# A rope slot more, a second buffer for q's low part, a later ternary and single weight staging in the projection of a cross-attention block

## The chip, the cores and the metric

The kernel runs on one core of one Trainium2 chip. The metric is the device time of one execution in microseconds. The kernel before has a median of 2295.37 us over 3 runs (2290.17 to 2295.42).

## The reference

The block is a gated cross-attention followed by a gated feed-forward, on x of 32 x 112 x 512 and a context of 32 x 375 x 128. Cut to what matters:

```python
x = x + tanh(g_xattn) * xattn(layernorm(x), ctx)
x = x + tanh(g_ffn) * ffn(layernorm(x), w1, w2)

def xattn(hidden_q, kv_c):                       # 16 heads
    q_hk  = (hidden_q @ Wq.T).reshape(B, S, 16, 128)
    q_big = rope(einsum('bshk,hkq->bshq', q_hk, w_kc_q))     # 384 wide
    q_r   = einsum('bshq,hqr->bhsr', q_big, W_qr)            # 64 wide
    k_r   = einsum('bld,hdr->bhlr', rope(kv_c), W_kr)
    attn  = softmax(einsum('bhsr,bhlr->bhsl', q_r, k_r))
    ...                                          # values, w_kc_kv, Wo

def weight_quant(w):                             # for w1 and w2
    scale = clip(mean(abs(w), -1), 1e-5)
    return clip(round(w / scale), -1, 1), scale  # ternary weights
```

## The kernel before

The program has three blocks that run one after the other: `project`, `attend`, `ffn`. The change lies in `project` alone. It normalises and transposes x, computes for each head the query, its widened form, its rope and its narrow form, absorbs W_kr into that and stores the result ("absorbed") for the attention. Beside that it makes ternary feed-forward weights and the product Wvo.

The rows of x are in 8 groups of 4 batches (448 columns). A unit is one head and one group, 128 in all: the first 16 units (PAIRED = 16) are heads 0 and 1 taken by turns over the groups as x is being prepared, then heads 2 to 15 take 8 units each. Every matmul in full precision is three passes over a high and a low part (`three`). One unit v goes:

- TensorE, `project_unit`: 12 matmuls (lines 403 to 405) from xT and WqT into PSUM bank 6.
- ScalarE, line 541: copies bank 6 to `q_high` (two buffers). VectorE, line 708: the rest into `q_low` (one buffer), after which bank 6 is free (`qT_ready`).
- TensorE, `enlarge`, one unit later: 9 matmuls into three of five PSUM banks, ends with `big_made`.
- VectorE, `rotate`: three cosine products (line 666) into the slot `rope[v % RS]` and the sine products (lines 669 and 672) into `rope_sin`. GpSimd, line 397: three adds.
- TensorE, `absorb`, once for each two units: 12 matmuls of half width (line 469) from two rope slots into bank 7, ends with `q_r_made`. ScalarE copies it (line 557), and four matmuls (line 421) and two copies give the absorbed form of both units.

All engines work in the order that the loop over units u gives: TensorE has projection u, a fill of the spare bank, enlarge u - 1, a fill, in even u the absorption of units u - 4 and u - 3, a fill. The fills are the transposes of x (line 416, only before unit 14), the last matmuls of the absorbed form (line 421, even units), Wvo (line 426; its low part is VectorE's line 616; every seventh unit or so, odd ones) and the transposes of the ternary weights (line 430, the units with g = 5 and 7 of a head). VectorE has in unit u: a read of the spare bank, q_low of u, statistics of x (before unit 12), the ternary, the rotation of u - 1, a read, `invert` of x's statistics.

A weight job lasts the eight units of one head, from head 2 on, eight jobs. In its step 0 ScalarE takes four absolute sums (line 568, into the scratch `junk`), in step 1 VectorE makes scales, in steps 2 to 5 GpSimd compares (line 393, `low`) and VectorE compares and subtracts (line 653, `tern`).

The waits that matter here:

```python
                if u >= 1:
                    dve.wait_ge(big_made, u)          # q_low has one buffer
            if v >= RS:
                dve.wait_ge(q_r_made, (v - RS) // 2 + 1)   # rope slot read
            if v >= 1:
                dve.wait_ge(summed, 3 * v - 2)        # rope_sin[0] added
```

The weights of a head come as fp32 into `wq_in` and `kc_in` (two buffers each) by SyncE's loads, and GpSimd splits them into high and low parts (`split_wq`, `split_kc`; lines 361 to 372) in the second and third unit of the head before. SyncE's queue is in order too: after the start its loads stand between the stores of the absorbed form, each of which waits for its copy.

Of the kernel before, what the change touches and what calls it, by code (L numbers as in the profile page):

```python
# [14 lines left out]
P = 128  # L15
# [19 lines left out]
EPS = 1e-5  # L35
MAGIC = 12582912.0
HR = 3
RS = 3
JOBS, W2JOBS = 8, 4
X_STEPS, W_STEPS = 8, 3  # L40

# [62 lines left out]
def project(nc, t, s, ident, gate_x, bank):  # L104
# [5 lines left out]
    def sem(name):  # L110
# [5 lines left out]
    xT = sb("xT", [P, 2, KT, NG, GT], F32R)  # L116
    cos_q, sin_q = sb("cos_q_sb", [P, 3, S]), sb("sin_q_sb", [P, 3, S])
    q_high = sb("q_high", [P, 2, GT], F32R)
    q_low = sb("q_low", [P, GT], F32R)
    rope = sb("rope", [P, RS, 3, GT])  # L120
    q_r = sb("q_r", [P, GT])
    rope_sin = sb("rope_sin", [P, 3, GT])
    absorbed = sb("absorbed", [P, 2, GT])
    wq_in = sb("wq_in", [P, 2, KT, K])
    kc_in = sb("kc_in", [P, 2, 3, P])
    kv_in = sb("kv_in", [P, DC])
    woT = sb("woT", [P, DM])
    wvo = sb("wvo_parts", [P, 2, DM], F32R)
# [10 lines left out]
    low = shared[:, HID + HID // 2:HID + HID // 2 + DM].bitcast(BF16).rearrange("p (i c) -> p i c", i=2)  # L139
    stage0 = shared[:, HID + HID // 2 + DM:2 * HID].bitcast(BF16)  # L140
    stage1 = sb("w_stage", [P, HID // 2], BF16)
    junk = sb("w_junk", [P, DM], BF16)
    total = sb("w_total", [P, 5])
    scale = sb("w_scale", [P, 3, 4])
    scale_out = sb("w_scale_out", [P, 4])
# [2 lines left out]
    x_got = [sem(f"x_got{i}") for i in range(2 * GB)]  # L148
    x_measured, x_step, x_rooted, normed, x_high = (
        sem("x_measured"), sem("x_step"), sem("x_rooted"), sem("x_normed"), sem("x_high"))  # L150
    wq_got, kc_got = [sem("wq_got0"), sem("wq_got1")], [sem("kc_got0"), sem("kc_got1")]
# [69 lines left out]
    def _(sp):  # L221
# [3 lines left out]
            sp.dma_start(rows[:, g % 2, b, :], t["x"][g * GB + b]).then_inc(x_got[g % 2 * GB + b], 16)  # L225

        def load_wq(h):
            if h >= 2:
                sp.wait_ge(wq_done, h - 1)
            sp.dma_start(wq_in[:, h % 2, :, :], t["WqT"][h]).then_inc(wq_got[h % 2], 16)  # L230

        def load_kc(h):
            if h >= 2:
                sp.wait_ge(kc_done, h - 1)
            sp.dma_start(kc_in[:, h % 2, :, :], t["Wkq"][h]).then_inc(kc_got[h % 2], 16)

        def load_r(h):
            if h >= HR:
# [74 lines left out]
            load_x(0, b)  # L313
        load_wq(0)
        load_kc(0)
        load_wq(1)
        for b in range(GB):
            load_x(1, b)
        load_kc(1)
        for h in range(HR):  # L320
            load_r(h)
# [5 lines left out]
        sp.dma_start(gate_f[:, :], t["g_ffn"].rearrange("(a b) -> a b", a=1).to_broadcast((P, 1))).then_inc(table_in, 16)  # L327
        for b in range(GB):
            load_x(2, b)
        for h in range(2, 4):  # L330
            load_wq(h)
            load_kc(h)
        for u in range(NU + 5):
            job, step = job_at(u)
            after_use(u, 0)
            after_use(u, 1)
            if PAIRED <= u < NU and units[u][1] == 4 and units[u][0] + 2 < H:
                load_kc(units[u][0] + 2)
                load_wq(units[u][0] + 2)
            after_use(u, 2)  # L340
            if u == PAIRED - 2:
                load_w(0)
            if job is not None:
                if step == 3:
                    store_scale(job)
                if step == 6 and job + 1 < JOBS:
                    load_w(job + 1)
# [6 lines left out]
    @block.gpsimd  # L354
    def _(pool):
        def split_kc(h):
            high, low_part = Wkq[:, h % HR, 0, :, :], Wkq[:, h % HR, 1, :, :]
            pool.wait_ge(kc_got[h % 2], (h // 2 + 1) * 16)
            if h >= HR:
                pool.wait_ge(big_made, last_unit(h - HR) + 1)  # L360
            nc.gpsimd.tensor_copy(high, kc_in[:, h % 2, :, :]).then_inc(kc_high, 1)
            pool.wait_ge(kc_high, h + 1)
            nc.gpsimd.tensor_tensor(low_part, kc_in[:, h % 2, :, :], high.bitcast(F32), ALU.subtract).then_inc(kc_done, 1)

        def split_wq(h):
            high, low_part = WqT[:, h % HR, 0, :, :], WqT[:, h % HR, 1, :, :]
            pool.wait_ge(wq_got[h % 2], (h // 2 + 1) * 16)
            if h >= HR:
                pool.wait_ge(q_made, last_unit(h - HR) + 1)
            nc.gpsimd.tensor_copy(high, wq_in[:, h % 2, :, :]).then_inc(wq_high, 1)  # L370
            pool.wait_ge(wq_high, h + 1)
            nc.gpsimd.tensor_tensor(low_part, wq_in[:, h % 2, :, :], high.bitcast(F32), ALU.subtract).then_inc(wq_done, 1)

        for h in range(2):
            split_wq(h)
            split_kc(h)
        for u in range(1, NU + 1):
            job, step = job_at(u)
            if u == NG:
                split_kc(2)  # L380
            if u == NG + 2:
                split_wq(2)
            if u > PAIRED and u < NU and units[u][1] == 2 and units[u][0] + 1 < H:
                split_wq(units[u][0] + 1)
            if u > PAIRED and u < NU and units[u][1] == 1 and units[u][0] + 1 < H:
                split_kc(units[u][0] + 1)
            if job is not None and 2 <= step < 6:
                i = step - 2
                pool.wait_ge(w_step, W_STEPS * (job + 1))
                if 4 * job + i >= 2:  # L390
                    pool.wait_ge(w_tern, 4 * job + i - 1)
                c = 0 if job < W2JOBS else i
                nc.gpsimd.tensor_scalar(low[:, i % 2, :], w_in[:, i, :], scale[:, 2, c:c + 1], None, ALU.is_lt).then_inc(w_low, 1)
            v = u - 1
            for m, j in enumerate(ORDER):
                pool.wait_ge(part_done, v * 3 + (m + 1))
                nc.gpsimd.tensor_tensor(rope[:, v % RS, j, :], rope[:, v % RS, j, :], rope_sin[:, j, :], ALU.add).then_inc(summed, 1)  # L397

    @block.tensor
    def _(pe):  # L400
# [48 lines left out]
        def enlarge(v):  # L449
            h, g = units[v]  # L450
            pe.wait_ge(kc_done, h + 1)
            pe.wait_ge(qT_ready, v + 1)
            for j in range(3):
                past = 3 * v + j - 5
                if past >= 0:
                    pe.wait_ge(part_done, past // 3 * 3 + (3 if past % 3 == 1 else 2))
                mm = three(big(v, j), Wkq[:, h % HR, 0, j, :], Wkq[:, h % HR, 1, j, :],
                           q_high[:, v % 2, :], q_low[:, :], True, True)
            mm.then_inc(big_made, 1)

        def absorb(p):
# [26 lines left out]
    def _(act):  # L488
# [46 lines left out]
        for u in range(NU + 5):  # L535
# [27 lines left out]
            if job is not None and step == 0:  # L563
                act.wait_ge(w_got, 16 * (job + 1))
                for i in range(4):
                    if 4 * job + i >= 1:
                        act.wait_ge(w_totalled, 4 * job + i)
                    nc.scalar.activation(junk[:, :], w_in[:, i, :], ACT.Abs, accum_out=total[:, i:i + 1]).then_inc(w_totalled, 1)

    @block.vector  # L570
    def _(dve):
# [129 lines left out]
        for u in range(NU + 5):  # L701
            job, step = job_at(u)
            spare(u, 0)
            if u < NU:
                dve.wait_ge(q_high_ready, u + 1)
                if u >= 1:
                    dve.wait_ge(big_made, u)
                nc.vector.tensor_tensor(q_low[:, :], bank[:, 6, 0:GT], q_high[:, u % 2, :].bitcast(F32), ALU.subtract).then_inc(qT_ready, 1)  # L708
            spare(u, 1)
            if u + 4 < PAIRED and u % 2 == 0:  # L710
                for b in range(GB):
                    measure(u // 2 + 2, b)
            if u + 4 < PAIRED and u % 2 == 1:
                aggregate(u // 2 + 2)
            if job is not None and 2 <= step < 6:
                ternary(job, step - 2)
            if job is not None and step == 1:
                weight_scale(job)
            if 1 <= u <= NU:
                rotate(u - 1)  # L720
            spare(u, 2)
            if u + 4 < PAIRED and u % 2 == 1:
                invert(u // 2 + 2)
# [774 lines left out]
```

## Time and profile before

| | |
|---|---|
| median of 3 runs | 2295.37 us (2290.17 to 2295.42) |
| the profiled execution | 2292.46 us, span 2290.7 us |
| mean granted TensorE clock | 0.974 |
| busy over the span | TensorE 92%, VectorE 69%, ScalarE 49%, GpSimd 73% |
| first instruction of `attend` | 985.4 us |

The span is the time from the first to the last profiled instruction. Times in the rows are counted from the span's start. "PE" is TensorE, "PEld" its weight loads (beside the matmuls), "DVE" VectorE, "ACT" ScalarE, "POOL" GpSimd, "SP" SyncE; a q behind an engine is its queue, which issues and waits. L403 is line 403 of the kernel. In a timeline a row gives start and duration in us, then engine, line, operation, output<-inputs, shapes and count, and in brackets how long the engine was idle before it and what ended that. In a row by line, the durations are smallest, median and largest in ns. The clock is the granted share of TensorE's full speed. Busy times of matmuls overlap a little, so 100% is reached by back-to-back matmuls.

### The profile page before, as it was taken

The numbers are of one execution on the slowest core, as the hardware profiler recorded it, in microseconds if no ns is written. First come the engines' busy times: TensorE is split into PE (matmuls) and PEld (weight loads), VectorE is DVE, ScalarE is ACT, GpSimd is POOL, SyncE is SP. The second block draws the span as 40 slices with busy tenths as digits, with TensorE's granted clock in tenths as the row PEclk, the third lists the DMA queues.
The fourth block names the chain that finished last, engine by engine and source line by source line (L and its number), as shares of the span: only waits on it lengthen the run. The fifth ranks groups of instructions, "written<-read, shape, count | busy, mean of one in ns | idle before, by whom it ended". The sixth has DMA issues, their size and how long they took to land. (4 is left out here: it accounts for less than half of the span.)

```text
span 2290.7 us, 34717 instructions
## 1 busy us (share of the span) xinstructions
PE 2108.4 (92%) x11120; PEld 1634.4 (71%) x11120; DVE 1573.4 (69%) x3435; ACT 1129.0 (49%) x2623; POOL 1669.9 (73%) x1400
## 2 busy tenths in 40 slices
PE   5779999999999999947999999999999999979998
PEld 4556666666666666637998899988998999955554
DVE  6776777777676666635666666666666666659886
ACT  3332222222222111235666666666666666649996
POOL 2336666666655555457888988998988988839998
PEclk8899999999999999969999999999999999989999
DMA  4112222332222111172111121121121111111121
GB/s 134 53 38 84 86 96 88 88 86 78 86 71 73 59 59 48 50 259 91 52 51 45 51 58 50 50 57 44 49 58 49 50 50 46 43 51 38 65 65 51
DMA packets 146181, 154.68 MB, mean 68 GB/s; under 512 B 85562, under 2 KB 116820, under 8 KB 145108
## 3 DMA queue, kind: packets, MB, share of 16 engines
q1 hardware_dynamic: 143892, 144.09, 20.6%
q0 software_dynamic: 2112, 8.39, 1.0%
q8 instruction: 92, 1.51, 0.3%
q14 instruction: 85, 0.70, 0.1%
HBM read 95.81 MB, written 56.63 MB: 67 GB/s over the span
## 5 line engine op out<-in xcount | busy, mean ns | idle before, releaser
L397 POOL TENSOR_TENSOR rope<-rope,rope_sin 128x448 f32<-128x448 f32 x384 | 435.9, 1150 | 429.3 <-DVE rope_sin L669 355.2
L912 POOL TENSOR_SCALAR probs<-probs,r_sum 112x375 f32<-112x375 f32 x512 | 631.1, 1241 | 112.3 <-DVE r_sum L1096 112.1
L1090 DVE TENSOR_REDUCE neg_max<-bank 112x1 f32<-112x375 f32 x512 | 278.2, 543 | 161.5 <-PE bank L960 159.7
L1049 ACT CAST pT<-bank 125x336 fp32r<-125x336 f32 x512 | 225.7, 441 | 240.1 <-PE bank L968 239.5
L1101 DVE TENSOR_TENSOR pT<-bank,pT 125x336 fp32r<-125x336 f32 x512 | 256.0, 500 | 102.0 <-ACT pT L1049 97.9
L1041 ACT ACTIVATE probs<-bank,neg_max 112x375 f32<-112x375 f32 x512 | 297.7, 581 | 44.6 <-DVE neg_max L1090 30.4
L666 DVE TENSOR_TENSOR rope<-bank,cos_q_sb 128x448 f32<-128x448 f32 x384 | 236.0, 614 | 73.9 <-PE bank L469 73.8
L403 PE MATMUL bank<-xT,WqT 128*128 128x448 f32 x512 | 204.6, 400 | 60.7 <-DVE q_low L708 50.2
L541 ACT CAST q_high<-bank 128x448 fp32r<-128x448 f32 x128 | 68.1, 532 | 376.8 <-PE bank L405 376.8
L968 PE MATMUL bank<-ident,probs 112*125 112x112 f32 x1536 | 248.2, 270 | 2.1 <-DVE pT L1101 2.1
L968 PEld LDWEIGHTS bank<-ident,probs 112*125 112x125 f32 x1536 | 242.3, 190 | 4.5 <-POOL probs L912 3.8
L958 PE MATMUL bank<-kvT_parts,q_parts 128*112 128x376 f32 x512 | 184.6, 361 | 27.8 <-POOL q_parts L907 27.8
L994 PE MATMUL bank<-Wvo,ctx_ring 128*128 128x512 f32 x448 | 196.9, 439 | 1.6 <-DVE x_rows L1115 1.5
L404 PE MATMUL bank<-xT,WqT 128*128 128x448 f32 x512 | 192.0, 375 | 0.0
L405 PE MATMUL bank<-xT,WqT 128*128 128x448 f32 x512 | 192.0, 375 | 0.0
L403 PEld LDWEIGHTS bank<-xT,WqT 128*128 128x128 f32 x512 | 99.0, 193 | 125.2 <-issue 97.3
L996 PE MATMUL bank<-Wvo,ctx_ring 128*128 128x512 f32 x448 | 177.2, 396 | 0.0
L995 PE MATMUL bank<-Wvo,ctx_ring 128*128 128x512 f32 x448 | 176.6, 394 | 0.0
L960 PE MATMUL bank<-kvT_parts,q_parts 128*112 128x376 f32 x512 | 173.4, 339 | 0.0
L959 PE MATMUL bank<-kvT_parts,q_parts 128*112 128x376 f32 x512 | 172.9, 338 | 0.0
L469 PE MATMUL bank<-rope,Wr 128*64 128x448 f32 x768 | 163.9, 562 | 1.7 <-POOL rope L397 1.7
L1263 POOL TENSOR_SCALAR hid_q<-hid 128x1024 bf16<-128x1024 f32 x56 | 155.5, 2816 | 9.0 <-ACT hid L1370 8.8
(135 smaller groups left out, 4769.2 us busy)
## 6 DMA issues: line engine op xcount, KB each, us to landing
absorbed_scratch<-absorbed SPq DMA_DIRECT2D x128, 224.0 KB, 2.1
QC<-absorbed_scratch SPq DMA_DIRECT2D x128, 224.0 KB, 2.7
rows_then_weights<-in_L_ffn_w SPq DMA_DIRECT2D x8, 1024.0 KB, 5.5
wvo_scratch<-wvo_parts SPq DMA_DIRECT2D x16, 512.0 KB, 2.8
Wvo<-wvo_scratch POOLq DMA_DIRECT2D x4, 2048.0 KB, 18.0
rows_then_weights<-in_x SPq DMA_DIRECT2D x32, 224.0 KB, 2.6
x_rows<-in_x SPq DMA_DIRECT2D x28, 256.0 KB, 4.5
x_scratch<-x_rows SPq DMA_DIRECT2D x28, 256.0 KB, 2.1
```

The costliest lines, as they stand in the source:

```text
L397: nc.gpsimd.tensor_tensor(rope[:, v % RS, j, :], rope[:, v % RS, j, :], rope_sin[:, j, :], ALU.add).then_inc(summed, 1)
L403: nc.tensor.matmul(out, a_high, b_high, start=start, stop=False)
L404: nc.tensor.matmul(out, a_high, b_low, start=False, stop=False)
L405: return nc.tensor.matmul(out, a_low, b_high, start=False, stop=stop)
L666: return nc.vector.tensor_tensor(seen(r[:, j, :]), seen(big(v, j)), table(cos_q, j), ALU.mult)
L912: nc.gpsimd.tensor_scalar(probs[:, m % PR, :], probs[:, m % PR, :], r_sum[:, 1, m % CH:m % CH + 1], None, ALU.mult).then_inc(scaled, 1)
L968: mm = nc.tensor.transpose(probs_out(m)[:, j, :], probs[:, m % PR, j * LP:(j + 1) * LP], ident[0:S, 0:S])
L994: nc.tensor.matmul(out_rows, high, w["Wvo"][:, h, 0, :], start=(h == 0), stop=False)
L1041: nc.scalar.activation(probs[:, m % PR, :], score_in(m), ACT.Exp, bias=neg_max[:, m % CH:m % CH + 1], accum_out=r_sum[:, 0, m % CH:m % CH ...
L1049: nc.scalar.copy(pT[:, n % 2, 0, :, u, :], probs_out(m)).then_inc(p_high, 1)
L1090: nc.vector.tensor_reduce(neg_max[:, m % CH:m % CH + 1], score_in(m), AX.X, ALU.max, negate=True).then_inc(maxed, 1)
L1101: nc.vector.tensor_tensor(pT[:, n % 2, 1, :, u, :], probs_out(m), pT[:, n % 2, 0, :, u, :].bitcast(F32), ALU.subtract).then_inc(p_low, 1)
```

## The change

Six edits, all in `project`:

- the rope slots go from three to four (`RS`), so that `rotate` waits for the absorption one pair earlier in odd units;
- `q_low` has two buffers, and its wait on `big_made` looks one unit further back;
- VectorE does the ternary of a unit behind the rotation and no longer ahead of it;
- `wq_in` and `kc_in` have one buffer each; a load waits until the head before has been split;
- the loads of heads 1 and 3 and the order of the two loads within a head move in SyncE's queue;
- ScalarE's absolute sums write their elementwise result into `low` and not into `junk`, which is gone.

```diff
-RS = 3
+RS = 4
-    q_low = sb("q_low", [P, GT], F32R)
+    q_low = sb("q_low", [P, 2, GT], F32R)
-    wq_in = sb("wq_in", [P, 2, KT, K])
-    kc_in = sb("kc_in", [P, 2, 3, P])
+    wq_in = sb("wq_in", [P, KT, K])
+    kc_in = sb("kc_in", [P, 3, P])
-    junk = sb("w_junk", [P, DM], BF16)
         def load_wq(h):
-            if h >= 2:
-                sp.wait_ge(wq_done, h - 1)
-            sp.dma_start(wq_in[:, h % 2, :, :], t["WqT"][h]).then_inc(wq_got[h % 2], 16)
+            if h >= 1:
+                sp.wait_ge(wq_done, h)
+            sp.dma_start(wq_in[:, :, :], t["WqT"][h]).then_inc(wq_got, 16)
...
         load_kc(0)
-        load_wq(1)
         for b in range(GB):
             load_x(1, b)
+        load_wq(1)
         load_kc(1)
...
         for b in range(GB):
             load_x(2, b)
-        for h in range(2, 4):
-            load_wq(h)
-            load_kc(h)
+        load_wq(2)
+        load_kc(2)
...
             if PAIRED <= u < NU and units[u][1] == 4 and units[u][0] + 2 < H:
+                load_wq(units[u][0] + 2)
                 load_kc(units[u][0] + 2)
-                load_wq(units[u][0] + 2)
+            if u == PAIRED - 1:
+                load_wq(3)
+                load_kc(3)
...
                 mm = three(big(v, j), Wkq[:, h % HR, 0, j, :], Wkq[:, h % HR, 1, j, :],
-                           q_high[:, v % 2, :], q_low[:, :], True, True)
+                           q_high[:, v % 2, :], q_low[:, v % 2, :], True, True)
...
-                    nc.scalar.activation(junk[:, :], w_in[:, i, :], ACT.Abs, ...)
+                    nc.scalar.activation(low[:, 0, :], w_in[:, i, :], ACT.Abs, ...)
...
                 dve.wait_ge(q_high_ready, u + 1)
-                if u >= 1:
-                    dve.wait_ge(big_made, u)
-                nc.vector.tensor_tensor(q_low[:, :], bank[:, 6, 0:GT], q_high[:, u % 2, :]...)
+                if u >= 2:
+                    dve.wait_ge(big_made, u - 1)
+                nc.vector.tensor_tensor(q_low[:, u % 2, :], bank[:, 6, 0:GT], q_high[:, u % 2, :]...)
...
-            if job is not None and 2 <= step < 6:
-                ternary(job, step - 2)
             if job is not None and step == 1:
                 weight_scale(job)
             if 1 <= u <= NU:
                 rotate(u - 1)
+            if job is not None and 2 <= step < 6:
+                ternary(job, step - 2)
```

`load_kc` changes as `load_wq` does, and `split_wq` and `split_kc` read the single buffers.

## Rows read from the trace of the kernel before

**Rows 1.** Windows of three stretches: busy PE, PEld, DVE, ACT, POOL; granted clock; DMA.

```profile
17.00:178.00 161.00, 122.16 (x531) 88.65 (x531) 115.62 (x249) 54.79 (x98) 50.14 (x46) 0.87 0.19 59
178.00:640.00 462.00, 427.00 (x2004) 293.49 (x2004) 328.29 (x592) 124.89 (x251) 294.20 (x257) 0.99 0.28 86
640.00:967.00 327.00, 306.77 (x1408) 211.99 (x1408) 223.29 (x391) 65.88 (x127) 179.97 (x164) 1.00 0.16 59
```

**Rows 2.** Line 541 in two windows: count, durations in ns, first and last start.

```profile
L541 ACT CAST q_high<-bank x65: 515/533/535, 181.4 to 642.8; 128x448 fp32r<-128x448 f32 x65
...
L541 ACT CAST q_high<-bank x48: 532/533/534, 642.8 to 964.5; 128x448 fp32r<-128x448 f32 x48
```

**Rows 3.** Chain of waits, 640 to 967 us: total, times, longest.

```profile
PE bank L403 <- DVE q_low L708: 20.6, 24, 0.9
```

**Rows 4.** Timelines of one pair of units: start, duration, engine, work, idle before.

```profile
839.36 0.47 PE L403 MATMUL bank<-xT,WqT 128*128 128x448 f32 x1
...
843.32 0.36 PE L404 MATMUL bank<-q_low,Wkq 128*128 128x448 f32 x1
843.52 0.36 PE L405 MATMUL bank<-q_high,Wkq 128*128 128x448 f32 x1
...
842.10 0.53 ACT L541 CAST q_high<-bank 128x448 fp32r<-128x448 f32 x1 [2.09 <-PE bank L405]
...
843.99 0.62 DVE L708 TENSOR_TENSOR q_low<-bank,q_high 128x448 fp32r<-128x448 f32 x1 [0.42 <-PE bank L405]
...
844.76 0.44 PE L403 MATMUL bank<-xT,WqT 128*128 128x448 f32 x1 [0.88 <-DVE q_low L708]
...
852.78 0.47 PE L403 MATMUL bank<-xT,WqT 128*128 128x448 f32 x1
...
852.97 0.62 DVE L666 TENSOR_TENSOR rope<-bank,cos_q_sb 128x448 f32<-128x448 f32 x1 [1.79 <-PE bank L469]
```

**Rows 5.** Timelines of GpSimd and VectorE around one comparison and its ternary.

```profile
330.06 1.57 POOL L393 TENSOR_SCALAR rows_then_weights<-rows_then_weights,w_scale 128x512 bf16<-128x512 f32 x1
...
337.53 1.57 POOL L393 TENSOR_SCALAR rows_then_weights<-rows_then_weights,w_scale 128x512 bf16<-128x512 f32 x1
...
331.66 0.75 DVE L653 SCALAR_TENSOR_TENSOR rows_then_weights<-rows_then_weights,w_scale 128x512 bf16<-128x512 f32 x1 [2.14 <-POOL rows_then_weights L393]
```

**Rows 6.** Timelines of ScalarE, TensorE and VectorE in three other odd units.

```profile
302.75 0.63 ACT L568 ACTIVATE w_junk<-rows_then_weights 128x512 bf16<-128x512 f32 x1
...
305.65 0.52 ACT L541 CAST q_high<-bank 128x448 fp32r<-128x448 f32 x1
...
351.16 0.44 PE L403 MATMUL bank<-xT,WqT 128*128 128x448 f32 x1 [0.42 <-DVE q_low L708]
...
830.57 0.62 DVE L708 TENSOR_TENSOR q_low<-bank,q_high 128x448 fp32r<-128x448 f32 x1 [0.55 <-PE bank L405]
```

**Rows 7.** Waits before 178 us, and VectorE's timeline at the end.

```profile
DVE rope L666 <- PE bank L469: 4.8, 5, 1.8
...
972.58 0.62 DVE L666 TENSOR_TENSOR rope<-bank,cos_q_sb 128x448 f32<-128x448 f32 x1 [1.65 <-PE bank L469]
```

**Rows 8.** Timelines of SyncE's loads and of GpSimd at the start.

```profile
6.77 0.64 SPq L235 DMA_DIRECT2D kc_in<-in_Wkq  x1
...
11.26 0.43 SPq L327 DMA_DIRECT2D gate_f<-in_g_ffn  x1
...
10.53 0.99 POOL L363 TENSOR_TENSOR Wkq<-kc_in,Wkq 128x384 fp32r<-128x384 f32 x1
```

**Rows 9.** DMA issues by line: count, KB each, us to landing.

```profile
gate_f<-in_g_ffn SPq DMA_DIRECT2D x1, 0.5 KB, 6.3
```

**Rows 10.** Timelines of VectorE and GpSimd after a rotation at the start.

```profile
150.24 0.18 DVE L592 RECIPROCAL x_small<-x_small 112x4 f32<-112x4 f32 x1
150.46 1.00 DVE L594 TENSOR_TENSOR x_small<-x_small 112x4 f32<-112x4 f32 x1
...
150.29 1.15 POOL L397 TENSOR_TENSOR rope<-rope,rope_sin 128x448 f32<-128x448 f32 x1 [0.62 <-DVE rope_sin L672]
```

More of the change, by code:

```diff
@@ L150, in project @@
         sem("x_measured"), sem("x_step"), sem("x_rooted"), sem("x_normed"), sem("x_high"))
-    wq_got, kc_got = [sem("wq_got0"), sem("wq_got1")], [sem("kc_got0"), sem("kc_got1")]
+    wq_got, kc_got = sem("wq_got"), sem("kc_got")
     r_got, wo_got, kv_got = sem("r_got"), sem("wo_got"), sem("kvw_got")
@@ L227, in load_wq @@
         def load_wq(h):
-            if h >= 2:
-                sp.wait_ge(wq_done, h - 1)
-            sp.dma_start(wq_in[:, h % 2, :, :], t["WqT"][h]).then_inc(wq_got[h % 2], 16)
+            if h >= 1:
+                sp.wait_ge(wq_done, h)
+            sp.dma_start(wq_in[:, :, :], t["WqT"][h]).then_inc(wq_got, 16)
         def load_kc(h):
-            if h >= 2:
-                sp.wait_ge(kc_done, h - 1)
-            sp.dma_start(kc_in[:, h % 2, :, :], t["Wkq"][h]).then_inc(kc_got[h % 2], 16)
+            if h >= 1:
+                sp.wait_ge(kc_done, h)
+            sp.dma_start(kc_in[:, :, :], t["Wkq"][h]).then_inc(kc_got, 16)
         def load_r(h):
@@ L357, in split_kc @@
             high, low_part = Wkq[:, h % HR, 0, :, :], Wkq[:, h % HR, 1, :, :]
-            pool.wait_ge(kc_got[h % 2], (h // 2 + 1) * 16)
+            pool.wait_ge(kc_got, 16 * (h + 1))
             if h >= HR:
                 pool.wait_ge(big_made, last_unit(h - HR) + 1)
-            nc.gpsimd.tensor_copy(high, kc_in[:, h % 2, :, :]).then_inc(kc_high, 1)
+            nc.gpsimd.tensor_copy(high, kc_in[:, :, :]).then_inc(kc_high, 1)
             pool.wait_ge(kc_high, h + 1)
-            nc.gpsimd.tensor_tensor(low_part, kc_in[:, h % 2, :, :], high.bitcast(F32), ALU.subtract).then_inc(kc_done, 1)
+            nc.gpsimd.tensor_tensor(low_part, kc_in[:, :, :], high.bitcast(F32), ALU.subtract).then_inc(kc_done, 1)
         def split_wq(h):
             high, low_part = WqT[:, h % HR, 0, :, :], WqT[:, h % HR, 1, :, :]
-            pool.wait_ge(wq_got[h % 2], (h // 2 + 1) * 16)
+            pool.wait_ge(wq_got, 16 * (h + 1))
             if h >= HR:
                 pool.wait_ge(q_made, last_unit(h - HR) + 1)
-            nc.gpsimd.tensor_copy(high, wq_in[:, h % 2, :, :]).then_inc(wq_high, 1)
+            nc.gpsimd.tensor_copy(high, wq_in[:, :, :]).then_inc(wq_high, 1)
             pool.wait_ge(wq_high, h + 1)
-            nc.gpsimd.tensor_tensor(low_part, wq_in[:, h % 2, :, :], high.bitcast(F32), ALU.subtract).then_inc(wq_done, 1)
+            nc.gpsimd.tensor_tensor(low_part, wq_in[:, :, :], high.bitcast(F32), ALU.subtract).then_inc(wq_done, 1)
         for h in range(2):
@@ L567, in _ @@
                         act.wait_ge(w_totalled, 4 * job + i)
-                    nc.scalar.activation(junk[:, :], w_in[:, i, :], ACT.Abs, accum_out=total[:, i:i + 1]).then_inc(w_totalled, 1)
+                    nc.scalar.activation(low[:, 0, :], w_in[:, i, :], ACT.Abs, accum_out=total[:, i:i + 1]).then_inc(w_totalled, 1)
     @block.vector
@@ L705, in _ @@
                 dve.wait_ge(q_high_ready, u + 1)
-                if u >= 1:
-                    dve.wait_ge(big_made, u)
-                nc.vector.tensor_tensor(q_low[:, :], bank[:, 6, 0:GT], q_high[:, u % 2, :].bitcast(F32), ALU.subtract).then_inc(qT_ready, 1)
+                if u >= 2:
+                    dve.wait_ge(big_made, u - 1)
+                nc.vector.tensor_tensor(q_low[:, u % 2, :], bank[:, 6, 0:GT], q_high[:, u % 2, :].bitcast(F32), ALU.subtract).then_inc(qT_ready, 1)
             spare(u, 1)
```

## The prediction, made before the changed kernel ran

> **What bounds the kernel now.** I first cut the execution into stretches [rows 1]. The projection fills the first 985 of 2290.7 us and nothing of the later phases is touched by the diff, so I look there alone. From 178 us on TensorE is busy for 92 to 94% at a granted clock of 0.99 and 1.00, VectorE for about 70%, GpSimd for 55 to 64%: TensorE is the bound, and what is to be had is its idle time and nothing else. Before 178 us (the units that share their time with the layer norm of x) it is busy for 76%, at a mean granted clock of 0.87, that is for a quarter of the time at the lower of its two levels (1.2 of 2.4 GHz).
>
> Then the pace by unit, from the copies to q_high, one a unit: 64 units in 642.8 - 181.4 = 461.4 us with the weight jobs (7.21 each), 47 in 964.5 - 642.8 = 321.7 us without (6.84) [rows 2]. Without jobs the waits say that TensorE waits for one thing only, q_low of line 708, 24 times in 24 pairs of units, 20.6 us [rows 3].
>
> The timeline of one pair shows the order [rows 4]. The odd unit's projection starts at 839.36, the even one's at 844.76, the next odd one's at 852.78: 5.40 + 8.02 = 13.42 us a pair. In the even unit TensorE goes from projection through the other matmuls to the next projection without a gap. VectorE waits too, 1.79 us a pair, at line 666 for the matmuls of line 469, which read the rope slot that it wants to fill. In the odd unit, the one from 839.36, the last matmul of enlarge starts at 843.52, q_low only at 843.99, since it waits for that matmul's end (big_made) before it may overwrite the single buffer, though q_high was copied from 842.10 on. The next projection needs q_low, because both use PSUM bank 6, and comes at 844.76.
>
> In the job stretch there is more: VectorE stands 2.14 us before a ternary for GpSimd's comparison; the comparison runs behind the rope adds, the rotation behind the ternary, and that ring sets a unit at 7.47 us (330.06 to 337.53) [rows 5].
>
> **Part by part.** *Two buffers for q_low.* q_low may start when q_high is there: 842.10 + 0.53 + about 0.1 = 842.73 (0.1 is what it takes now from the end of the matmul, 843.88, to 843.99), ends at 843.35, and 0.15 later (844.61 to 844.76 now) the projection could start: 843.50. TensorE comes free at 843.52 + 0.20 = 843.72, 0.20 being its step from matmul to matmul (843.32 to 843.52). So the odd unit starts its successor at 843.72 and not 844.76: 1.04 us a pair [rows 4]. The margin is 0.2 us.
>
> Will VectorE be free then? Set the even unit's projection at 0 and the pair at 8.02 + 4.36 = 12.38. Enlarge ends at 5.7: VectorE is idle from 851.18 on, so its q_low began at 850.56 and enlarge ended 0.11 before that, 5.7 after 844.76. A rotation takes 4.0: 223.29 us busy in 47.8 units are 4.67, less 0.62 for q_low [rows 1, 4]. It goes from 5.8 to 9.8, q_low of the odd unit is wanted at 8.02 + 3.37 = 11.4; enlarge of the odd unit ends at 12.5, its rotation goes from 12.65 to 16.65, that is to 4.3 in the next pair, and the even q_low has until 8.0. It fits, but only if the first rotation starts at 5.8.
>
> *Four rope slots* are what allows that: now the rotation that could start at the end of q_low waits until 852.97 for the absorbing matmuls, 1.8 us [rows 4]. With four slots it looks to the absorption of the pair before, long done. Alone this part moves no TensorE work from 178 us on; with it, VectorE is not late next.
>
> For the odd units with another fill [rows 6]: one with the eight transposes of line 430 waits 0.42 at its end and not 0.88, so 5.40 - 0.42 = 4.98 us. A Wvo fill puts line 616 ahead of q_low, and q_low then waits 0.55 for big_made: about 0.53 is saved, of 6.25 us 5.72 are left. Both together: an estimate of 5.84, with the transposes in the wait. The four absolute sums of ScalarE last from 302.75 until q_high is copied at 305.65, 2.9 us, where in a plain odd unit ScalarE is idle for 2.09 before that copy: q_high comes 0.8 late, which big_made hid so far. Less the margin of 0.2 that is 0.6 us a job, 5 in all [rows 4, 6].
>
> Without jobs: 24 pairs, 6 of them with a Wvo fill: 18 x 1.04 + 6 x 0.53 = **22 us**.
>
> *The ternary behind the rotation.* With jobs I sum the units instead of the waits: 32 even ones of 8.02 = 256.6; odd: 11 plain of 4.36 = 48.0, 11 with a transposing fill of 4.98 = 54.8, 5 with Wvo of 5.72 = 28.6, 5 with both of 5.84 = 29.2; with the 5 for the absolute sums 422 us against 461.4: **39 us**. This takes the ring through the comparison as cut. GpSimd per pair: six adds of 1.15 and two comparisons of 1.57, 10.0 of 12.38 us [rows 5, 10]; the comparison of a unit ends in the gap before its first add, some 2.5 us before the ternary asks for it. Splits add 1.6 to 1.9 in two units of eight; they make adds late that nobody waits for within two units.
>
> *The ternary and the GpSimd port.* Where it moves to, it starts as the third rope add starts, and both read only SBUF. The trace has the like once a pair at the start: line 594, two tiny operands, takes 1.00 us and ends at 151.46 where the add that began at 150.29 ends at 151.44; line 592 of the same size takes 0.18 [rows 10]. The bounds: no cost, or one add, 1.15, before each of the 32 ternaries. After that rotation VectorE's next instruction, line 592, started at 150.24, the add at 150.29, so I take it that the ternary goes first and the add waits 0.75, which GpSimd has to spare (11.5 of 12.38). The Trainium skill (SBUF — State Buffer, Who interferes with whom) has that a VectorE instruction with two SBUF inputs and a GpSimd one that reads SBUF exclude each other for the whole instruction, the first to issue winning; the trace agrees as far as line 594 goes, and the sum by it is the same as mine if the ternary wins, and that of the first rival below if not.
>
> *Single staging.* At the start SyncE now stands until the first split of Wkq is done (10.53 + 0.99 = 11.52 us) before it issues the second Wkq load, which went out at 6.77 [rows 8]. All behind it moves by 4.6 us (the second load of Wq, 0.47, has gone ahead of it, not away), the last gate from 11.26 to about 15.9; a gate lands 6.3 us after its issue [rows 9], so at 22.2, half a microsecond after VectorE's loop could begin, and in that loop it waits longer for TensorE and ScalarE anyway. I take 0, bounds 0 and 4.6 us. The later loads go out at the fifth unit of a head (two heads ahead), three units after the split that frees the buffer, five units (31 us) before the next split, and even the slowest small load shown needs 6.3: 0, and the swapped order of the two is nothing. Head 3's loads go out once, one unit after the first job weights and two units before their splits: 0.
>
> *The shared sum buffer* (ScalarE writes to low and not junk) has the same shape and nobody reads low then: 0.
>
> *The start*, before 178 us: five waits at line 666 for line 469, 4.8 us [rows 7], go, one each in units 4, 8, 10, 12 and 14. The chain there is invert, normalise, fill, read, four statistics, rotation, read, fill, enlarge, read, rotation, and q_low is not on it. **4.5 us**, bounds 0 and 12 (each half-clock stretch that goes with them gives one or two more). *The end*: the last rotation starts after the one before it, 1.65 us sooner than 972.58 [rows 7]: **1.6 us**.
>
> Sum: 22 + 39 + 4.5 + 1.6 = 67 us. The profiled execution took 2292.46 us (span 2290.7, 1.8 around it), 0.1% below the median 2295.37 and within the three runs. 2292.5 - 67 = 2225.5; I say **2225**.
>
> **Rivals.** (A) *The add wins against the ternary.* The ternary takes 1.9 us, the odd q_low of such a pair ends at 13.4 and not 12.0 (pairs at 12.38), and a pair stays at about 13.5. 16 pairs x 1.1 = 18 us back: 2243; at the upper bound, 32 x 1.15 = 37: 2262. For: line 594. Against: 150.24 is before 150.29. Chance 0.2.
> (B) *The wait goes from big_made to something as late*: the margin of 0.2 us at q_low is missed, by VectorE's rotation or ScalarE's copy. Half of the 1.04 would stay: 28 us back, 2253. Against: ScalarE is busy for a fifth of the time [rows 1]. Chance 0.08.
> (C) *No real change*: the pace is held by GpSimd's adds or by VectorE, whose in-order queues leave the ring intact. For: VectorE's 70%, and a slack of only 0.2 us at q_low. Against: TensorE's own wait names q_low 24 times of 24. 2285 to 2299. Chance 0.03.
> (D) *Slower: a staged load comes after its split wants it.* GpSimd then stands at the split with the adds of two units behind it, and the rotation, the PSUM banks and TensorE behind those. Price: the lateness, 12 heads times. It has 25 us of room (31 less 6.3) and decides only from 25 + 67 / 12 = 31 us of delay at SyncE, which would have to stand behind a store for as long. 2300 or more. Chance 0.03.
> The forecast as summed (2210 to 2237): 0.66.
>
> **The numbers.** Likeliest 2225. Downward the start's bound and half-clock stretches that vanish give 2210; upward A's middle and B's stay in. Range 2210 to 2254; it leaves out C, D, A's upper bound. A measurement tells 0.3% (7 us) from none. Faster by more than that: 0.66 + 0.2 + 0.08 = 0.94; within 0.03; slower 0.03.
>
> **What would show it.** The copies to q_high: 64 units in about 422 us, 47 in about 300. TensorE's wait for q_low near nothing outside of job starts and Wvo units; a plain pair at 12.4 us with 8.02 for its even unit; line 666 without waits for line 469; line 653 without a wait for line 393, at 0.75 us each and the third add at 1.9 us (mine) or 1.9 and 1.15 (A). The start to 178 us shorter by 3 to 12. Wrong: a pair at 13.4, or an idle TensorE with a new name in the waits (part_done, spare_read, normed), or a clock below 0.98 after 178 us.

## The result, and the profile after

The changed kernel takes 2211.14 us (median of 4 runs, 2207.98 to 2216.61) where the kernel before takes 2292.77 (4 runs, the three shown above and one more). The ratio is 0.9647, with a 95% interval of 0.9622 to 0.9672: 81.6 us less. The forecast was 2225 and 67 us, its range 2210 to 2254: the median lies 1.1 us inside it, and one of the four runs below it. The profiled execution of the changed kernel is the slowest of the four, 2216.61 us with a span of 2214.8, so between the two traces there are 75.9 us to find.

The same three stretches as in [rows 1], cut where the changed kernel has units 16 and 80 (span of the stretch, busy PE, PEld, DVE, ACT, POOL, granted clock, DMA):

```profile
17.00:176.00 159.00, 121.76 (x529) 90.11 (x530) 115.68 (x250) 53.87 (x96) 50.75 (x46) 0.87 0.21 64
176.00:591.00 415.00, 411.95 (x2001) 290.02 (x2000) 332.80 (x590) 125.32 (x252) 308.92 (x256) 1.00 0.31 95
591.00:890.00 299.00, 297.74 (x1394) 209.97 (x1394) 223.38 (x388) 65.51 (x126) 177.53 (x163) 1.00 0.18 65
```

TensorE is busy for more than 99% of both stretches behind 176 us, where it had 92 and 94%, and the granted clock stays at its upper level (1.00). The copies to q_high give the pace, as [rows 2] did (count, durations in ns, first and last start):

```profile
L542 ACT CAST q_high<-bank x65: 512/532/535, 179.0 to 594.1; 128x448 fp32r<-128x448 f32 x65
...
L542 ACT CAST q_high<-bank x48: 532/532/534, 594.1 to 892.3; 128x448 fp32r<-128x448 f32 x48
```

64 units with jobs take 415.1 us, down from 461.4; 47 without take 298.2, down from 321.7. The first 16 units end 2.4 us earlier (179.0 for 181.4), and behind the last copy the end of the projection and the wait for the next block are 3.2 us shorter (20.9 to 17.7). Together 46.3 + 23.5 + 2.4 + 3.2 = 75.4 us; attention and feed-forward stay within 0.5 us of what they were. So the whole gain lies where the change was made.

The waits that are left (total, times, longest): two of TensorE's in the job stretch, then VectorE's in front of the rotation and TensorE's for q_low in the stretch without jobs, where the last was 20.6 us in [rows 3]:

```profile
PE bank L404 <- DVE q_low L709: 3.0, 10, 0.5
PEld bank L404 <- DVE wvo_parts L617: 2.4, 3, 0.8
...
DVE rope L667 <- PE bank L406: 31.8, 41, 1.3
...
PE bank L404 <- DVE q_low L709: 1.3, 6, 0.2
```

And one pair of units, the one that answers to [rows 4], from TensorE's, ScalarE's and VectorE's timelines:

```profile
776.45 0.47 PE L404 MATMUL bank<-xT,WqT 128*128 128x448 f32 x1
...
780.61 0.37 PE L406 MATMUL bank<-q_high,Wkq 128*128 128x448 f32 x1
780.81 0.37 PE L404 MATMUL bank<-xT,WqT 128*128 128x448 f32 x1
...
779.19 0.53 ACT L542 CAST q_high<-bank 128x448 fp32r<-128x448 f32 x1 [2.09 <-PE bank L406]
...
779.75 0.62 DVE L709 TENSOR_TENSOR q_low<-bank,q_high 128x448 fp32r<-128x448 f32 x1 [1.58 <-ACT q_high L542]
781.01 0.62 DVE L667 TENSOR_TENSOR rope<-bank,cos_q_sb 128x448 f32<-128x448 f32 x1 [0.64 <-PE bank L406]
...
788.73 0.47 PE L404 MATMUL bank<-xT,WqT 128*128 128x448 f32 x1
```

q_low now starts at 779.75, while enlarge still runs, and is done at 780.37. TensorE goes from the last matmul of enlarge (780.61) to the next projection (780.81) in its own step of 0.20. The rotation starts at 781.01, behind the matmul that it needs (line 406) and no longer behind line 470, as line 469 is called now. A pair takes 788.73 - 776.45 = 12.28 us; 12.38 was forecast, 13.42 it was.

The start of SyncE's queue and of GpSimd answers to [rows 8]:

```profile
12.15 0.35 SPq L234 DMA_DIRECT2D kc_in<-in_Wkq  x1
...
16.33 0.43 SPq L326 DMA_DIRECT2D gate_f<-in_g_ffn  x1
...
11.13 0.99 POOL L364 TENSOR_TENSOR Wkq<-kc_in,Wkq 128x384 fp32r<-128x384 f32 x1
13.35 0.61 POOL L371 CAST WqT<-wq_in 128x512 fp32r<-128x512 f32 x1 [1.22 <-DMA wq_in<-in_WqT]
```

The second Wkq load goes out at 12.15 behind the split that ended at 12.12, the last gate at 16.33 (11.26 before; 15.9 was estimated), and GpSimd waits 1.22 us for the second Wq. No wait on a weight load appears after that.

The last rotation starts at 898.15, right behind the one before it, without the 1.65 us of [rows 7]:

```profile
896.87 1.26 DVE L673 TENSOR_TENSOR rope_sin<-bank,sin_q_sb 64x448 f32<-64x448 f32 x2
898.15 0.62 DVE L667 TENSOR_TENSOR rope<-bank,cos_q_sb 128x448 f32<-128x448 f32 x1
```

The step that did not come as forecast is the port. The trace has both outcomes, two ternaries (line 654) with the rope adds (398) and comparisons (394) beside them:

```profile
219.09 0.75 DVE L654 SCALAR_TENSOR_TENSOR rows_then_weights<-rows_then_weights,w_scale 128x512 bf16<-128x512 f32 x1
...
219.13 1.72 POOL L398 TENSOR_TENSOR rope<-rope,rope_sin 128x448 f32<-128x448 f32 x1 [0.60 <-DVE rope_sin L673]
...
315.96 1.73 DVE L654 SCALAR_TENSOR_TENSOR rows_then_weights<-rows_then_weights,w_scale 128x512 bf16<-128x512 f32 x1
...
316.01 1.14 POOL L398 TENSOR_TENSOR rope<-rope,rope_sin 128x448 f32<-128x448 f32 x1 [0.59 <-DVE rope_sin L673]
317.12 2.00 POOL L394 TENSOR_SCALAR rows_then_weights<-rows_then_weights,w_scale 128x512 bf16<-128x512 f32 x1
```

At 219.09 the ternary runs its 0.75 us and the add takes 1.72 instead of 1.13. At 315.96 the ternary starts 0.05 us ahead of the add all the same and takes 1.73: the add goes through in 1.14, and then the comparison behind it is held up instead, 2.00 for 1.57. Nine of the 32 ternaries take 1.0 us or more: five lose the port in that way and take 1.73 to 1.79, and four (1.00 to 1.02) meet an add that has run for 0.7 us already. What losing costs TensorE is seen in units 20 and 21, the second of which starts at 210.47:

```profile
212.23 1.79 DVE L654 SCALAR_TENSOR_TENSOR rows_then_weights<-rows_then_weights,w_scale 128x512 bf16<-128x512 f32 x1
213.94 0.61 DVE L709 TENSOR_TENSOR q_low<-bank,q_high 128x448 fp32r<-128x448 f32 x1
...
215.27 0.45 PE L404 MATMUL bank<-xT,WqT 128*128 128x448 f32 x1
```

The gap ahead of q_low is gone, but q_low still ends 0.7 us before the next projection, and the pair takes 12.71 us, as units 28 and 29 do, where no ternary loses.

### The profile page after: what moved, and what is told of

It is laid out like the page before. It is cut to its first block and busy times, and to the rows that moved or that the text cites. A ratio compares the mean times of both kernels' runs of the same rounds, so it can differ in the third digit from the quotient of the medians.

```text
span 2214.8 us, 34686 instructions
## 1 busy us (share of the span) xinstructions
PE 2085.3 (94%) x11091; PEld 1633.8 (74%) x11120; DVE 1580.3 (71%) x3435; ACT 1127.9 (51%) x2623; POOL 1682.6 (76%) x1400
## 5 line engine op out<-in xcount | busy, mean ns | idle before, releaser
L398 POOL TENSOR_TENSOR rope<-rope,rope_sin 128x448 f32<-128x448 f32 x384 | 449.0, 1184 | 338.5 <-DVE rope_sin L670 273.6
L404 PE MATMUL bank<-xT,WqT 128*128 128x448 f32 x512 | 200.8, 392 | 14.7 <-DVE xT L613 10.4
L406 PE MATMUL bank<-xT,WqT 128*128 128x448 f32 x512 | 189.6, 370 | 0.0
L405 PE MATMUL bank<-xT,WqT 128*128 128x448 f32 x512 | 189.6, 370 | 0.0
L997 PE MATMUL bank<-Wvo,ctx_ring 128*128 128x512 f32 x448 | 177.2, 396 | 0.0
L673 DVE TENSOR_TENSOR rope_sin<-bank,sin_q_sb 64x448 f32<-64x448 f32 x256 | 159.2, 622 | 3.4
```

The lines of the kernel that those rows point to most:

```text
L404: nc.tensor.matmul(out, a_high, b_high, start=start, stop=False)
L405: nc.tensor.matmul(out, a_high, b_low, start=False, stop=False)
```

## The experiments

Each was timed beside the kernel before, whose median in these sets was 2292.86, 2294.36 and 2291.88 us. The stretches below come from the starts of the copies to q_high in each trace: the start up to unit 16, 64 units with jobs, 47 without; they are taken before rounding, so a last digit can differ from the rows.

| kernel | median us | ratio (95% interval) | to unit 16 | jobs | without |
|---|---|---|---|---|---|
| before | 2292.86 | | 181.4 | 461.4 | 321.7 |
| staging and the sums' target alone | 2292.57 | 1.0002 (0.9992 to 1.0012) | 179.3 | 460.1 | 321.8 |
| the same and four rope slots | 2281.74 | 0.9959 (0.9944 to 0.9974) | 177.2 | 457.7 | 322.0 |
| q_low alone | 2271.60 | 0.9913 (0.9898 to 0.9927) | 178.8 | 455.9 | 310.6 |
| ternary alone | 2292.63 | 0.9999 (0.9988 to 1.0010) | 183.2 | 461.1 | 321.7 |
| ternary one unit later | 2269.28 | 0.9900 (0.9883 to 0.9916) | 184.6 | 437.2 | 321.1 |
| changed, without q_low | 2261.45 | 0.9861 (0.9846 to 0.9876) | 175.1 | 437.7 | 321.8 |
| changed, without the slot | 2259.81 | 0.9857 (0.9836 to 0.9878) | 179.2 | 443.1 | 311.4 |
| changed, without the ternary | 2246.11 | 0.9795 (0.9781 to 0.9810) | 173.4 | 447.8 | 298.4 |
| changed | 2211.14 | 0.9647 (0.9622 to 0.9672) | 179.0 | 415.0 | 298.2 |
| changed, late statistics | 2202.47 | 0.9604 (0.9590 to 0.9618) | 164.0 | 415.1 | 298.4 |
| and early invert | 2189.41 | 0.9556 (0.9542 to 0.9571) | 149.5 | 415.5 | 298.3 |

The first 16 units are the loose part of the table: the changed kernel and the one without the moved ternary run the same code there, since no ternary comes before unit 16, and stand at 179.0 and 173.4. TensorE's granted clock falls to its lower level behind idle stretches there, as behind 39.0 us in the changed kernel's trace, where it is busy for 0.6 of 4.5 us and then runs at 0.50 of full speed. It does not do so in the same places in each execution: between 37 and 57 us the granted clock is 0.74 on the mean there and 0.83 in the trace without the moved ternary. Between kernels whose edits should not change them, the two columns to the right differ by up to 0.9 us without jobs and 1.3 with them.

**Staging alone.** The changed kernel with `RS = 3`, one `q_low` and the ternary in its old place. Against the kernel before, that leaves the moved loads and these lines:

```diff
-    wq_in = sb("wq_in", [P, 2, KT, K])
-    kc_in = sb("kc_in", [P, 2, 3, P])
+    wq_in = sb("wq_in", [P, KT, K])
+    kc_in = sb("kc_in", [P, 3, P])
...
-    junk = sb("w_junk", [P, DM], BF16)
...
```

> The kernel before with single staging, the moved loads and the absolute sums written to low, nothing else. My theory (these edits cost and give nothing, the later loads have 25 us of room): 2289 to 2297 us, q_low's wait and the 7.47 us ring unchanged. Rival (staging is part of the gain or eats some of it): the start longer by the full 4.6 us, or GpSimd waiting for wq_in or kc_in at the heads, 2298 or more.

2292.57 us, no difference that could be told: by themselves the edits neither cost nor give anything. What they give is room, 4608 bytes in each partition (2048 and 1536 for the staging, 1024 for `junk`), against 7168 for the slot (5376) and the second `q_low` (1792). Four rope slots and two `q_low` beside the old staging were not run.

**Four rope slots** (and the staging).

```diff
-RS = 3
+RS = 4
```

> Single staging and four rope slots, q_low single and the ternary ahead of the rotation as before. My theory: without jobs TensorE is still held by q_low's wait for big_made, a pair stays at 13.42 us; the ring through the comparison stays at 7.47; only the five waits of the start (4.8 us) and the end (1.6) can go: 2286 to 2293. Rival (the rope slot is what holds the pairs): a pair under 13.2 us and 2275 or less.

2281.74 us, 11 us less and 4 below what was expected. The 322.0 us without jobs are untouched, as said: q_low's wait holds the pair at 13.42. Against staging alone the trace has 2.1 us at the start, 2.4 in the jobs and 1.3 at the end; the medians say 10.8. Of the rest, 1.8 us lie in attention and feed-forward, which no edit touches, and 3.4 in how far the two profiled executions lie from their medians; neither is explained.

**Two buffers for q_low.**

```diff
-    q_low = sb("q_low", [P, GT], F32R)
+    q_low = sb("q_low", [P, 2, GT], F32R)
...
-                if u >= 1:
-                    dve.wait_ge(big_made, u)
+                if u >= 2:
+                    dve.wait_ge(big_made, u - 1)
...
```

> The kernel before with two buffers for q_low alone. My theory: with three rope slots the odd rotation starts after the absorbing matmuls, at 8.2 in the pair, and ends at 12.2; the odd q_low comes behind it, to 12.9, TensorE goes on at 13.0: 0.4 of the 1.04 us a pair, 9 us in the 24 pairs without jobs. With jobs the ring at 7.47 stays and only the other units gain, 6 us: 2272 to 2284. Rival (q_low's wait is the whole cause of TensorE's idle time, the rope slot bears no part): pairs at 12.4, 22 us and 10 with jobs, 2261 or less.

2271.60 us, 0.4 below what was expected and far from the rival's 2261. A pair without jobs takes 13.00 us in its trace, as worked out. This is what is late there (waits in 640 to 945 us, then VectorE and TensorE in one pair):

```profile
DVE rope L666 <- PE bank L469: 89.5, 24, 3.7
...
PE bank L403 <- DVE q_low L708: 9.7, 23, 0.5
...
837.59 0.63 DVE L666 TENSOR_TENSOR rope<-bank,cos_q_sb 128x448 f32<-128x448 f32 x1 [3.74 <-PE bank L469]
...
841.64 0.62 DVE L708 TENSOR_TENSOR q_low<-bank,q_high 128x448 fp32r<-128x448 f32 x1
...
842.42 0.44 PE L403 MATMUL bank<-xT,WqT 128*128 128x448 f32 x1 [0.49 <-DVE q_low L708]
```

VectorE stands 3.74 us at line 666 for the absorbing matmuls, the rotation ends at 841.6, q_low stands behind it in the queue until 842.27, TensorE waits 0.49 for it. With q_low's own wait gone the rope slot's came to the front, and twice as long as in [rows 4].

**The ternary behind the rotation.**

```diff
-            if job is not None and 2 <= step < 6:
-                ternary(job, step - 2)
             if job is not None and step == 1:
                 weight_scale(job)
             if 1 <= u <= NU:
                 rotate(u - 1)
+            if job is not None and 2 <= step < 6:
+                ternary(job, step - 2)
```

> The kernel before with the ternary behind the rotation alone. My theory: the ring through the comparison opens, units with ternaries fall from 7.47 to the pace of 13.42 a pair, with 0.3 a pair lost since the ternary stands ahead of the odd q_low: 64 job units in about 440 instead of 461 us, nothing elsewhere: 2270 to 2280. Rival A (the rope add holds the port against the ternary): the ternaries at 1.9 us and half of that gain gone, 2282 or more.

2292.63 us, nothing at all, and 461.1 us for the job units: this expectation fell. Its trace, VectorE, GpSimd and TensorE in the third job:

```profile
322.77 1.26 DVE L672 TENSOR_TENSOR rope_sin<-bank,sin_q_sb 64x448 f32<-64x448 f32 x2
324.06 1.72 DVE L653 SCALAR_TENSOR_TENSOR rows_then_weights<-rows_then_weights,w_scale 128x512 bf16<-128x512 f32 x1
325.70 0.61 DVE L708 TENSOR_TENSOR q_low<-bank,q_high 128x448 fp32r<-128x448 f32 x1
...
324.10 1.13 POOL L397 TENSOR_TENSOR rope<-rope,rope_sin 128x448 f32<-128x448 f32 x1 [0.58 <-DVE rope_sin L672]
325.21 2.00 POOL L393 TENSOR_SCALAR rows_then_weights<-rows_then_weights,w_scale 128x512 bf16<-128x512 f32 x1
...
326.46 0.44 PE L403 MATMUL bank<-xT,WqT 128*128 128x448 f32 x1 [2.12 <-DVE q_low L708]
```

The ring through the comparison is gone: VectorE no longer waits for it. But the rotation ends at 324.03, late behind the three slots, the ternary comes next and loses the port (1.72 us), q_low stands behind both until 326.31, and TensorE waits 2.12 us. The wait had only changed its place. The time fits the rival's "2282 or more" as well, but the port is the smaller part: 19 of the 32 ternaries do not lose it, and had this one taken 0.75 us, q_low would have ended some 1.0 us sooner and TensorE still waited more than 1 us (an estimate, which the two timelines of the kernel without the slot, below, bear out).

**The ternary one unit later.** The comparison's result is then a unit old, and the ternary stands ahead of the rotation, in the time in which VectorE waits for its slot.

```diff
-            if job is not None and 2 <= step < 6:
-                ternary(job, step - 2)
+            if job is not None and 3 <= step < 7:
+                ternary(job, step - 3)
```

> The kernel before, with the ternary of a step done in the next unit's loop, ahead of the rotation as before: its comparison is then a unit old, and it no longer stands between the rotation and the next q_low. My theory (moving the ternary alone gave nothing since with three rope slots it stands between the late odd rotation and q_low, with the port on top): the ring opens here as well, in the even units the ternary lies in the 1.8 us wait for the rope slot, 64 job units in 436 to 445 us, 2266 to 2280. Rival (the comparison's ring was never what set the job units; GpSimd's adds or the port did): 455 us or more, 2286 to 2296.

2269.28 us, 64 job units in 437.2: the ring was worth 24 us by itself, with three slots and one q_low, in this place. It also meets GpSimd less: its ternaries take 741 to 795 ns, those of the changed kernel (second line) up to 1786 (smallest, median, largest, first and last start):

```profile
L653 DVE SCALAR_TENSOR_TENSOR rows_then_weights<-rows_then_weights,w_scale x32: 741/743/795, 209.3 to 611.1; 128x512 bf16<-128x512 f32 x32
...
L654 DVE SCALAR_TENSOR_TENSOR rows_then_weights<-rows_then_weights,w_scale x32: 750/753/1786, 199.9 to 581.5; 128x512 bf16<-128x512 f32 x32
```

It even runs beside a comparison that began 0.64 us earlier, and neither takes longer for it:

```profile
215.91 0.74 DVE L653 SCALAR_TENSOR_TENSOR rows_then_weights<-rows_then_weights,w_scale 128x512 bf16<-128x512 f32 x1
...
215.27 1.56 POOL L393 TENSOR_SCALAR rows_then_weights<-rows_then_weights,w_scale 128x512 bf16<-128x512 f32 x1
```

This place for the ternary, together with four slots and two `q_low`, was not run.

**One part taken out of the changed kernel.** The diffs are those above, backwards.

> The changed kernel with q_low single again. My theory: every pair at 13.42 us again; the ring stays open, so 64 job units take about 437 us, 47 without jobs 321; start as changed: 2262 to 2270. Rival (the slot and the ternary carry the gain): under 2240.

> The changed kernel with three rope slots again. My theory: the odd rotation starts at 8.2 in the pair and the odd q_low behind it is late: pairs at 13.0 without jobs, 13.7 where a ternary stands in between: 2250 to 2262. Rival (q_low alone would have done): pairs at 12.4 and 2215 or less.

> The changed kernel with the ternary ahead of the rotation again. My theory: 47 units without jobs at 298 us as in the changed kernel, the four or five units of a job in the ring at 7.47 again, so 64 job units in about 453 us: 2245 to 2258. Rival (the wait for the comparison was slack that TensorE's own wait covered): 2225 or less.

2261.45, 2259.81 and 2246.11 us, the first 0.6 us outside what was expected, the others inside, and none near its rival. Without q_low's second buffer the pairs are at 13.43 and the job units at 437.7 (437 expected). Without the ternary's move the job units take 447.8; 453 was expected. Without the slot the pairs are at 13.0 and, where a ternary stands ahead of the odd q_low and no Wvo unit is in them, at 13.7 if it wins the port and 14.7 if it loses. Here is one of each, ahead of the ends of units 26 and 27 (246.82 to 261.49, 14.67 us) and of units 34 and 35 (301.82 to 315.51, 13.69 us):

```profile
259.09 1.72 DVE L654 SCALAR_TENSOR_TENSOR rows_then_weights<-rows_then_weights,w_scale 128x512 bf16<-128x512 f32 x1
...
261.49 0.44 PE L404 MATMUL bank<-xT,WqT 128*128 128x448 f32 x1 [2.12 <-DVE q_low L709]
...
314.08 0.75 DVE L654 SCALAR_TENSOR_TENSOR rows_then_weights<-rows_then_weights,w_scale 128x512 bf16<-128x512 f32 x1
...
315.51 0.44 PE L404 MATMUL bank<-xT,WqT 128*128 128x448 f32 x1 [1.15 <-DVE q_low L709]
```

So with three slots a lost port costs TensorE 0.97 us (2.12 - 1.15), and the other 1.15 it waits even where the ternary wins.

**The start.** Two edits of VectorE's order, on top of the changed kernel.

```diff
-            if u + 4 < PAIRED and u % 2 == 0:
-                for b in range(GB):
-                    measure(u // 2 + 2, b)
             ...
             spare(u, 2)
+            if u + 4 < PAIRED and u % 2 == 0:
+                for b in range(GB):
+                    measure(u // 2 + 2, b)
```

> The changed kernel, and in the even units of the start VectorE takes the four statistics of x (2.46 us) behind the second read and not ahead of the rotation, where it now stands idle for the next fill. If my reading of the start is right (the chain is normalise, fill, read, statistics, rotation, read, fill, enlarge, read, rotation, invert) some 2 us in each of five units go: 2197 to 2206. Rival (the start is held by VectorE's total work or by TensorE at the lower clock): 2208 to 2214.

```diff
             if u + 4 < PAIRED and u % 2 == 1:
                 aggregate(u // 2 + 2)
+                invert(u // 2 + 2)
             ...
-            if u + 4 < PAIRED and u % 2 == 1:
-                invert(u // 2 + 2)
```

> The kernel with the late statistics, and in the odd units of the start the six small operations of invert ahead of the rotation, so that ScalarE's normalise runs beside the rotation. If the chain of the start goes through invert, normalise, fill and read as I read it: VectorE's idle 1.6 us behind q_low and the 0.8 us that invert loses beside the rope add go in five pairs, 2188 to 2198. Rival (VectorE's own 16 us of work a pair is the bound by now): 2199 to 2204.

2202.47 and 2189.41 us, both inside what was expected. VectorE's wait between ScalarE's and its own read of the transposed x, in 30 to 160 us, is what went (changed kernel, late statistics, early invert):

```profile
DVE xT L613 <- ACT xT L505: 33.3, 18, 3.0
...
DVE xT L613 <- ACT xT L505: 20.0, 15, 2.2
...
DVE xT L613 <- ACT xT L505: 10.4, 13, 1.8
```

With both, unit 16 comes at 149.5 instead of 179.0 us, of which a few belong to the spread of that stretch. The granted clock changed with the waits. Up to unit 16, in the same order (columns as in [rows 1]):

```profile
17.00:179.00 162.00, 124.76 (x545) 92.62 (x545) 118.07 (x255) 54.78 (x98) 51.90 (x48) 0.87 0.20 63
...
17.00:164.00 147.00, 117.53 (x545) 86.29 (x545) 117.80 (x255) 54.60 (x99) 52.11 (x49) 0.92 0.22 70
...
17.00:149.50 132.50, 111.87 (x545) 82.61 (x547) 110.86 (x254) 54.15 (x99) 52.09 (x48) 0.97 0.25 76
```

The same 545 matmuls keep TensorE busy for 124.8, 117.5 and 111.9 us, 12.9 us less in the end. How much of that lay on the start's chain was not separated, so the shorter chain and the higher clock share the gain. This kernel beats both others, with a ratio of 0.9556 (0.9542 to 0.9571).

## Why the prediction came out as it did

**TensorE is the bound, and its idle time the most that can be had: shown.** It is idle for less than 1% now behind unit 16, and the gain there is its former waits.

**The odd unit's 1.04 us, and the 22 us without jobs: shown,** 23.5 measured. The pair is 12.28 and not 12.38, for a reason that the sum did not have: the first matmul of a projection that had waited took 0.44 us (844.76 in rows 4), one that follows at once takes 0.37 (780.81). That is 0.07 of the 0.10 us by which the even unit, too, got shorter, from 8.02 to 788.73 - 780.81 = 7.92 us. The Wvo units took 5.58 and not 5.72. On the other side the 47 intervals shown hold one odd unit less than the 24 that were summed, 21 us of the 22; with 2 for the even units and 0.8 for Wvo that is the 23.5.

**Four slots as what allows that: shown.** Alone they leave the pair at 13.4, without them it is 13.0, and half of the gain without jobs is gone (q_low alone gives 11.1 of 23.5, the changed kernel without the slot 10.3). "Alone this part moves no TensorE work from 178 us on" holds without jobs; with them it is 2.4 us, where two traces without the slot differ by 1.3, and the time of that kernel fell by more than its trace shows.

**The job stretch, 39 us: the mechanism right, the size too small.** It measured 46.3. From projection to projection the odd units with transposes take 4.79 and not 4.98, those with both fills 5.65 and not 5.84: the wait of 0.42 in rows 6 counts from the modelled end of the last transpose, while the next matmul could have started 0.16 earlier, as 0.88 stands for 1.04 in the plain unit. That is 3.0 us in 16 units. ScalarE's absolute sums cost the odd unit of a job's first pair 0.40 us (4.76 for 4.36; with Wvo 0.27, 5.85 for 5.58) where 0.6 was put, 2.2 in eight jobs; the even units give 1.3 in all and the five plain Wvo units 0.7. Together these are the 7.2 us from 422.2 to 415.0.

**The ternary goes first at the port: wrong.** The step was read from one place, where 150.24 came before 150.29. With the same lead of 0.05 us the ternary wins in most cases and loses in some, and a few meet an add that has long begun. The rival drawn from it had its price wrong as well: it let both ternaries of a pair lose, and 1.1 us fall on TensorE each time. In the changed kernel TensorE waits for q_low 3.0 us in the whole job stretch, and a pair with a lost port takes as long as its like without one (12.71 us, at 212.23), because VectorE's gap ahead of the odd q_low takes up the loss. Where the rotation ends late, in the kernels with three slots, that gap is missing and the same loss costs 0.97 us, a part of the 2.12 us of TensorE's wait that eats what the open ring gives. So the Trainium skill's rule (SBUF — State Buffer, Who interferes with whom) that the two exclude each other for a whole instruction agrees with the trace in kind where an add and the ternary meet; it does not, as far as GpSimd's recorded times go, for a comparison already under way (215.91 above, 0.74 us), and there the measurement decides. That the first to issue wins cannot be read from the profile's start times when they lie 0.05 us apart.

**Single staging at nothing: shown,** 0.0 us by its own run (1.0002), with the estimate for the last gate 0.4 us off. Its rival, a late load, did not come.

**The start, 4.5 us:** the profile has 2.4, but that stretch differs by 5.6 between two executions of the same code. On the mean of the four traces with four slots unit 16 is at 176.2, of the six traces with three at 181.1 us, which fits 4.5 and proves little more. The same spread may be why the profiled execution is 5 us slower than the median, and so behind part of the distance between 75.9 and 81.6; the other executions have no trace to show it. **The end, 1.6 us:** 1.65 for the rotation, and another 1.5 that was not traced to a wait. From the last copy to q_high to the next block it is 17.7 us with both the slot and the second buffer, 19.6 without the buffer, 19.4 without the slot.

**The rivals.** B (the margin at q_low missed) and C (no change) did not occur: q_low ends at 780.37, and with 0.15 behind it TensorE could start at 780.52, 0.3 before it does. D did not occur. A did in part: the add won against five of the 32 ternaries, without the price that was put on it.

That 2211.14 falls inside the range, by 1.1 us, is in part luck. The lower end of 2210 was drawn for the start and the clock, and the start gave 2.4 us and not 4.5; what brought the time down there was the job stretch, 7 us more than its term, and 6 us between the medians and the traces, for neither of which the range had a bound.

What the forecast lacked as a whole is that the three edits are worth little one by one. The single runs give 11, 21 and 0 us, 32 in sum, for 82 together: each takes away one of three waits that lie behind one another in VectorE's queue, and the next one takes its place, as the traces of q_low alone (the slot's wait) and of the ternary alone (q_low's) show.

## What to carry to other kernels

Where one in-order engine serves several waits in a row, write the whole pair of units out on one clock and ask which of its waits is next; an edit that measured at nothing may be worth 35 us when the other two are in. Work whose input comes from a slower engine goes where its result is a unit old, not right behind the work that the bound engine waits for. Memory that a staging buffer holds is worth giving up if its load has tens of microseconds to spare (an estimate of 25 us here, and no cost measured), because a slot elsewhere may need it.

## What the runs showed of the hardware

A VectorE instruction with two SBUF inputs (the ternary, 128 x 512) and GpSimd's add hold each other up in both directions: the ternary goes from 0.75 to 1.79 us, the add from 1.13 to 1.72. Which one gives way is not decided by a recorded lead of 0.05 us. A comparison that starts while the ternary runs goes from 1.57 to 2.00 us; one that by GpSimd's recorded times began 0.64 us before it did not hold the ternary up (0.74 us). And of the same code, the first 160 to 180 us of this kernel, in which TensorE pauses and its granted clock changes level, end up to 5.6 us apart, where 415 us at the upper level repeat within 0.5 us.
